# VectorE takes a residual and its statistics behind a copy, and a later layernorm chain runs one head on

### Which function is being tuned?

```python
x = x + attn(_layernorm(x), ...)            # 16 heads of 64, softmax, Wo, bo
x = x + xattn(_layernorm(x), ctx, ctx, mask, ...)   # 16 heads of 8, 512 keys
h = _layernorm(x)
scores = softmax(h @ gate_w); topk_w, topk_idx = top_k(scores, 2)   # normalised to w_per_expert
for e in range(8):
    y = y + w_per_expert[:, e:e+1] * ((silu(h @ w_gate[e]) * (h @ w_up[e])) @ w_down[e])
x = x + y + (silu(h @ ws_gate) * (h @ ws_up)) @ ws_down
```

### Which lines change?

On VectorE the entries of `BETWEEN` for a head now come behind the copy of the first half of the turned probabilities, and no longer ahead of it. The turn of the second layernorm of batch 0, its copy, the gate, the shift and the gate's exponential are entered one head later each; the residual stays at n = 27. The title's "first layer's second residual" is the entry at n = 3.

```diff
     N_SELF + 27: [("residual2", 0, 0)],
-    N_SELF + 29: [("turn2", 0, 0)],
-    N_SELF + 30: [("turned2", 0, 0)],
-    N_SELF + 31: [("gate", 0, 0)],
-    N_SELF + 32: [("shift", 0, 0)],
-    N_SELF + 33: [("gate_exp", 0, 0)],
+    N_SELF + 30: [("turn2", 0, 0)],
+    N_SELF + 31: [("turned2", 0, 0)],
+    N_SELF + 32: [("gate", 0, 0)],
+    N_SELF + 33: [("shift", 0, 0)],
+    N_SELF + 34: [("gate_exp", 0, 0)],
 }
...
                     probs_evac(g - 1, 1)
-                if not (cycle(g) and g < N_SELF):
-                    for what in BETWEEN.get(g, ()):
-                        between(what)
                 if 0 <= n - LAG_T < N_CROSS:
                     dve.wait_ge(s_turn2a, n - LAG_T + 1)
                     nc.vector.tensor_copy(prob2_t[(n - LAG_T) % PT_SLOTS][:, 0:2, :],
                                           ps[:, PT_BANK, :].rearrange("p (k t) -> p k t", k=2)).then_inc(s_pt2a, 1)
+                if not (cycle(g) and g < N_SELF):
+                    for what in BETWEEN.get(g, ()):
+                        between(what)
                 if n in O_READY:
```

### What did one profiled run look like?

How to read it: one execution, slowest core, us unless ns; L and a number is a source line. 1 busy time by engine, 2 the same in 40 slices (tenths; PEclk the granted TensorE clock), 3 DMA queues, 4 the chain that set the end, 5 groups by cost and what they waited for, 6 DMA issues and landing times.

```text
span 203.1 us, 4608 instructions
## 1 busy us (share of the span) xinstructions
PE 192.5 (95%) x1626; PEld 152.6 (75%) x1626; DVE 156.9 (77%) x414; ACT 137.1 (67%) x318; POOL 96.6 (48%) x145
## 2 busy tenths in 40 slices
PE   7899999899999899996999999999799999999995
PEld 7778877677877676765666757656468799999994
DVE  2569998668768895979889999998963876458744
ACT  2399968688668687676889989989687232452220
POOL 7579307778476678607729993000420017500430
PEclk9999999999999999998899999999999999999999
DMA  6980406803555015589502400000000000000001
GB/s 161 380 222 4 155 2 194 276 0 47 64 60 65 5 40 125 83 121 128 132 0 61 98 2 0 5 0 3 0 3 0 5 0 0 3 0 13 3 1 38
DMA packets 13301, 12.69 MB, mean 62 GB/s; under 512 B 1072, under 2 KB 11312, under 8 KB 13280
## 3 DMA queue, kind: packets, MB, share of 16 engines
q1 hardware_dynamic: 12176, 11.15, 25.4%
q10 hardware_dynamic: 1008, 1.06, 1.6%
q0 software_dynamic: 96, 0.20, 0.6%
HBM read 10.96 MB, written 1.44 MB: 61 GB/s over the span
## 4 chain that ended last, share of the span: by engine, by line
PE 76%; DVE 10%; issue 4%; DMA 3%; ACT 2%; POOL 2%; SPq 1%; DVEq 0%
PE ps L994 13%; PE ps L953 12%; PE ps L1018 8%; PE ps L879 7%; PE ps L930 7%; PE ps L895 6%; PE ps L912 6%; PE ps L763 6%; PE ps L851 4%; DMA wk<-in_L_xattn_Wk 3%; PE ps L776 3%; DVE low L1218 3%; DVE q_t L1228 2%; ACT prob L636 2%; DVE prob_t L1291 1%
## 5 line engine op out<-in xcount | busy, mean ns | idle before, releaser
L1228 DVE CUSTOM_DVE_ANT_0 q_t<-ps,mask_add 128x512 f32<-128x512 f32 x64 | 41.4, 685 | 2.5 <-PE ps L912 2.5
L510 POOL TENSOR_TENSOR prob<-prob,rec 128x512 f32<-128x512 f32 x32 | 32.7, 1048 | 21.9 <-DVE rec L1287 21.9
L636 ACT ACTIVATE prob<-ps,low 128x256 f32<-128x256 f32 x64 | 29.5, 485 | 7.0 <-DVE low L1218 7.0
L670 ACT ACTIVATE q_t<-q_t,low 128x512 f32<-128x512 f32 x44 | 29.4, 723 | 0.0
L953 PEld LDWEIGHTS ps<-ident,q_t 128*128 128x128 f32 x176 | 20.5, 146 | 5.9 <-issue 3.5
L1218 DVE TENSOR_REDUCE low<-ps 128x2 f32<-128x512 f32 x32 | 20.5, 684 | 5.9 <-PE ps L851 5.8
L656 ACT ACTIVATE q_t<-ps 128x512 f32<-128x512 f32 x18 | 10.6, 599 | 21.1 <-PE ps L994 21.1
L549 POOL TENSOR_TENSOR place_k<-place_k 128x256 f32<-128x256 f32 x10 | 7.3, 735 | 36.3 <-DVE place_k L1253 36.3
L953 PE MATMUL ps<-ident,q_t 128*128 128x128 f32 x176 | 24.3, 283 | 0.3 <-DVE prob L1345 0.3
L1274 DVE TENSOR_TENSOR q_t<-q_t,ps 128x512 f32<-128x512 f32 x18 | 12.2, 685 | 11.3 <-PE ps L994 7.0
L912 PE MATMUL ps<-k_stack,q_stack 72*128 72x512 bf16 x64 | 19.4, 390 | 0.0
(11 more groups left out here) (184 smaller groups left out, 470.3 us busy)
## 6 DMA issues: line engine op xcount, KB each, us to landing
k_stack<-k_dram SPq DMA_DIRECT2D x18, 128.0 KB
wg<-in_L_ffn_w_gate SPq DMA_DIRECT2D x1, 1024.0 KB, 5.5
wu<-in_L_ffn_w_up SPq DMA_DIRECT2D x1, 1024.0 KB, 8.0
q_stack<-q_dram SPq DMA_DIRECT2D x6, 144.0 KB
k_dram<-prob SPq DMA_DIRECT2D x1, 768.0 KB, 3.6
w_in<-in_L_attn_Wq ACTq DMA_DIRECT2D x2, 256.0 KB, 5.8
context<-in_ctx SPq DMA_DIRECT2D x1, 512.0 KB, 6.2
w_in<-in_L_attn_Wv SPq DMA_DIRECT2D x1, 512.0 KB, 8.1
```

The lines of the kernel that those rows point to most:

```text
L510: nc.gpsimd.tensor_tensor(pr, pr, rec1[:, s % 2, r, :].unsqueeze(2).to_broadcast([P, C, S]), ALU.mult).then_inc(s_norm1, 1)
L636: e = nc.scalar.activation(prob1[:, s % 3, r, c * S:(c + 1) * S], ps[:, 2 * (s % 2) + r, c * S:(c + 1) * S], ACT.Exp, bias=low1[:, s % 2, ...
L670: nc.scalar.activation(prob2[n % 3][:, c, :], score2[n % 2][:, c, :], ACT.Exp, bias=low2[:, n % 2, c:c + 1], scale=-1.0).then_inc(s_exp2, 1)
L1228: nc.vector.tensor_tensor_reduce(out=score2[n % 2][:, c, :], in0=ps[:, 2 * (n % 2) + c, :], in1=mask_add[:, c, :], scale=1.0, scalar=3e38, ...
```

### How fast was the old version?

| what | value |
|---|---|
| median of three runs | 204.1 us (203.88 to 204.63) |
| the profiled execution | 204.96 us |
| its span in the profile | 203.1 us |
| TensorE matmul busy | 192.5 us (95%) |
| VectorE busy | 156.9 us (77%) |
| ScalarE busy | 137.1 us (67%) |
| GpSimd busy | 96.6 us (48%) |
| share of TensorE in the chain that ended last | 76% |

### Did it help?

Run time went up by 1.0%.

The changed kernel takes 206.06 us (median of 6 runs, 205.35 to 206.78) against 204.05 us of the kernel before (6 runs, 203.04 to 204.63): the ratio is 1.0105 with a 95% interval of 1.008 to 1.013. It is 2.0 us slower. The profiled execution took 206.15 us with a span of 204.3 us.

A forecast was written before the change was run, and what follows sets the result against it. TensorE was taken to carry most of the chain that ended last. 1.95 us idle less 0.35 us gives 1.6 us slower; a saved clock dip takes 1 us off, a new one adds some 1.5 us: 205.6 us, between 204.2 and 207.5.

The forecast's parts named there:

- the swap of ScalarE's tables: ScalarE, between batch 0's first two Silus: table load 1.28, exponential 0.22, load back 1.28 us, 2.78 us ahead of the second Silu.
- The path from ScalarE to TensorE: Second Silu through VectorE's list to TensorE's read of the division: 0.83 us of slack, 1.95 us become TensorE idle time.
- a new fall behind the new idle stretch: TensorE's clock after the new idle time: a new dip would add some 1.5 us.
- The new order at the residual near head 3: VectorE's copy first ends TensorE's 1.42 us wait early, but the next copy comes when it did; gain only through the clock.
- The hope for the clock: Behind head 3, a shorter idle stretch spares TensorE the fall to half clock: about 1 us, at even chances.
- The gain around the residual at head 27: Later turn removes TensorE's 0.63 us wait, but the gate's matmuls move to where it doesn't wait: 0.35 us left.

### Why was the prediction right, and where its terms were off?

**The main cause is the swap of ScalarE's tables.** The prediction said that the gate's exponential of batch 0, moved behind the first Silu, would need one table load for itself and one back for the second Silu, 2.78 us in all with the exponential. That is what happens: the second Silu begins 3.43 us after the first and not 0.49 us, 2.94 us more, of which the rows of the two loads and the exponential are 1.28 + 0.22 + 1.28 = 2.78 us. With the entry of that one exponential moved in the kernel before, and nothing else, the kernel took 205.76 us against 203.77 us of the kernel before on the same chip, a ratio of 1.0106, where the whole change gave 1.0105. With the exponential put ahead of the first Silu and the rest of the change kept, the kernel took 203.9 us (ratio 1.0007), and with a copy in its place, which needs no other table, 203.92 us (1.0011). The same order shows among the runs of that chip whose mean granted clock was 0.998 or more: medians of 203.63 us before, 205.60 us with the one entry moved, 203.84 us with the exponential first and 203.57 us with the copy.

The Trainium skill, "ScalarE: Activation LUTs", section "What ACT_TABLE_LOAD costs", gives a load of about 1283 ns and a drain of about 1380 ns for each switch, 2.66 us together. The load agrees with this case's 1.28 us. The drain does not show here: from the end of the first Silu (156.47 us) to the start of the exponential (157.78 us) it was 1.31 us, 1.28 us of it the load, and the measurement decides. The Trainium skill, "ScalarE: Activation LUTs", section "Table sets: the hidden batching unit", says to batch calls by set, which is what the change undid; it also says that every set has the cheap functions, copy among them, and the copy between two Silus indeed brought no load.

**The path from ScalarE to TensorE was read rightly, its slack a little too large.** The prediction followed the delay through VectorE's list (second hidden product, gate weights, division of the last heads' output) and took 0.83 us of slack off, the distance from the end of the division to TensorE's turn of it in the trace of before; it gave 1.95 us of idle TensorE. The trace after shows 1.98 us. Counted from the first Silu, the end of the division came 2.81 us later (9.85 for 7.04 us), and 2.81 - 0.83 = 1.98. The turn itself, however, began 2.14 us later: it started 0.16 us behind the end of the division (165.72 to 165.88 us), so only 0.67 of the 0.83 us could be used up. The idle time is smaller than this shift by about as much, because the turn had overlapped the matmuls ahead of it before (they ended at 164.83 us, it began at 164.68 us) and now starts into an idle engine. That these two cancel, so that the forecast idle time came out to 0.03 us, is luck; the loss was 2.14 us and not 1.95 us.

**Nothing behind it gave the time back, and no fall of the clock came on top.** The prediction kept 1.5 us for a new fall behind the new idle stretch. The time from the turn of o to the end was 38.4 us in both kernels, so nothing was made up there. The clock stayed at 1.00 (2.4 GHz) while TensorE was busy for 0.12 of 2 us and in the 2 us behind. From the first expert step to the turn of o, 2.14 us were lost, and the whole difference of the spans (+1.20 us) is this less 0.94 us by which the changed execution was ahead when the experts began.

**The new order at the residual near head 3 gave nothing by itself, as forecast.** The copy came first and the turn behind it started 3.30 us after head 0's turn and not 4.41 us. But the turn after that started 6.23 us after head 0's in both kernels: VectorE's work up to the copy that releases it is the same in sum. The wait of 1.42 us did not vanish, it moved: TensorE now waits 0.56 and 0.22 us for VectorE's minimum ahead of the next scores.

**The hope for the clock was the weakest term.** The prediction gave even chances that a shorter idle stretch near head 3 would spare the fall to half clock, worth 1 us. The profile after has it again, at 0.50 (1.2 GHz) from 94 to 96 us. The idle stretch of 1.42 us is also not enough to bring it: with the exponential alone moved, TensorE stood 1.41 us at the same place and the clock stayed at 1.00. The size was right: with the same instructions the fall made the stretch from head 0 to the experts 66.15 us in place of 65.09 us in the old order, and 65.92 in place of 64.98 us in the new. But it comes in some executions of a kernel and not in others: the mean granted clock was 0.992 in 4 of 25 runs of the kernel before and in 4 of 6 of the changed one, in 2 of 10 of it with the exponential ahead of Silu and in 4 of 10 with the copy. It was 0.992 in 6 of 10 with VectorE's order alone and in 1 of 4 with the exponential alone moved. On the one chip that makes 12 of 30 with the new order and 5 of 29 with the old. Whether VectorE's order makes the fall more frequent is open: the counts lean that way and are too small to settle it.

**The gain around the residual at head 27 was mis-sized.** The estimate was 0.35 us, from 0.63 us of wait that vanish and a gate that moves to where TensorE doesn't wait. Comparing executions without a fall of the clock, the kernel with the old order took 65.09 us from head 0 to the experts, and the new one 64.98 us with the exponential first and 64.96 us with the copy: 0.11 to 0.13 us. The gate's matmuls alone stand in the chain with 0.54 us now (150.44 us in the profile after), and waits of 0.22 us for ScalarE's exponential, 0.22 us for VectorE's minimum and 0.30 us for its copy stand where 0.63 and 0.50 us stood before. VectorE's order and the later turn also belong together: the order without the later turn made the wait for the normalised tokens 1.22 us instead of 0.63, and took 65.70 us for the stretch. That kernel was slower by a ratio of 1.0064 [1.0032, 1.0095]; the trace explains about half of it, and 6 of its 10 runs had the fall of the clock.

The terms as measured are 2.14 us lost less 0.11 us gained, 2.03 us, where the forecast had 1.95 - 0.35 = 1.6 us. So it was low in both terms. The medians are 2.01 us apart, but that they agree so closely is partly luck: the terms come from single executions, and the fall of about 1 us was in 4 of 6 runs of the changed kernel, while the clocks of the 6 runs of the kernel before are not on record. The forecast time also rounds its own sum down: 204.1 + 1.6 is 205.7 us, not 205.6 us.

### What carries over to other kernels?

Before an activation is moved in ScalarE's queue, look at the functions ahead of it and behind it: a 0.22 us exponential between two activations of another table cost 2.94 us there. Put on the side of its own table, ahead of both, it cost 0.42 us, which the slack took up. Then follow the delayed result through the queues of the other engines to the first instruction of the engine that sets the end, and take off the slack that the trace shows at that point. A wait that vanishes is not a gain: here 0.63 us vanished and 0.11 us were left, as a 0.54 us piece moved onto the chain and smaller waits came beside it.

### What did the runs show of the hardware?

A switch to another table took 1.31 us from the end of one activation to the start of the next, of which the load is 1.28 us, and a copy between two Silus took no load at all (the next Silu came 0.58 us behind the first). TensorE stood idle for 1.98 us and kept its full granted clock, while behind shorter ones near 92 us (0.56, 0.22 and 0.30 us), with 0.92 us of work from 92 to 94 us, it fell to 1.2 GHz in the profiled execution of the changed kernel and stayed at 2.4 GHz in that of the same kernel with the exponential ahead of Silu, whose instructions up to there are the same.
